# A three-stage language model tower: row gathers spread over the projections of an iteration, and the second value projections exchanged with the last tile of values

### What does this kernel compute?

```python
h = (tok_table[x] + pos_table[arange(512)] + seg_table[cummax(x == 102)]) * sqrt(256)
# attention on n = layernorm(h)
Q, K, V = heads16(n @ wq), heads16(n @ wk), heads16(n @ wv)     # 16 heads of 16
local = softmax(Q K^T / 4 over the last 64 positions) @ V
GQ = heads8(n @ wgq)                                            # 8 heads of 16
GK, GV = 64 means over 8 tokens of n @ wgk, n @ wgv
rem = (softmax(GQ GK^T / 4 over summaries up to the token's own) @ GV) @ r_out_w
h = h + (sigmoid(Q . gl) * local + sigmoid(Q . gr) * heads16(rem)) @ w_out
# experts on layernorm(h): scores against 8 centroids; each expert in turn takes
# the 2048 best tokens that are left; then per expert
r = h[its tokens]
out[its tokens] = r + gelu(layernorm(r) @ w1 + b1) @ w2 + b2
```

### Which lines change?

The indices and segment flags get two buffers each, so that "IDX" can run at the start of the iteration. Each of the four gathers becomes an entry of its own ("GET"), which waits until the matmul task ahead of the next projection ("Q" 0, "K" 0, "Q" 1, "K" 1) is done. The "EMB" entries move one place earlier each. At the end of the list "V" 2, "V" 3 and "RT" 0 move ahead of "S" 9, and "O" 3 moves behind it.

```diff
-        idx_now = sb("idx_now", [P, TS], I32)
-        seg_now = sb("seg_now", [P, TS])
+        idx_now = sb("idx_now", [P, 2, TS], I32)
+        seg_now = sb("seg_now", [P, 2, TS])
...
         ORDER = [
-            ("ET", 0, 1), ("ET", 1, 1), ("ML", 0, 0), ("OUT", 1, -1), ("RO", 0, -1),
-            ("S", 0, 0), ("G", 0, 1), ("RT", 1, -1), ("POOLX", 0, 1),
-            ("S", 1, 0), ("PK", 0, 1), ("Q", 0, 1), ("MT", 0, -1), ("RO", 1, -1), ("EMB", 0, 2),
-            ("S", 2, 0), ("K", 0, 1), ("WO", 0, -1), ("WO", 1, -1), ("MT", 1, -1), ("EMB", 1, 2),
-            ("S", 3, 0), ("Q", 1, 1), ("PV", 0, 1), ("WO", 2, -1), ("WO", 3, -1), ("EMB", 2, 2),
-            ("S", 4, 0), ("K", 1, 1), ("O", 0, 0), ("EMB", 3, 2), ("IDX", 0, 3), ("STATS", 0, 2),
+            ("ET", 0, 1), ("ET", 1, 1), ("ML", 0, 0), ("OUT", 1, -1), ("RO", 0, -1), ("IDX", 0, 3),
+            ("S", 0, 0), ("G", 0, 1), ("RT", 1, -1), ("POOLX", 0, 1), ("EMB", 0, 2),
+            ("S", 1, 0), ("PK", 0, 1), ("GET", 0, 3), ("Q", 0, 1), ("MT", 0, -1), ("RO", 1, -1), ("EMB", 1, 2),
+            ("S", 2, 0), ("GET", 1, 3), ("K", 0, 1), ("WO", 0, -1), ("WO", 1, -1), ("MT", 1, -1), ("EMB", 2, 2),
+            ("S", 3, 0), ("GET", 2, 3), ("Q", 1, 1), ("PV", 0, 1), ("WO", 2, -1), ("WO", 3, -1), ("EMB", 3, 2),
+            ("S", 4, 0), ("GET", 3, 3), ("K", 1, 1), ("O", 0, 0), ("STATS", 0, 2),
             ("S", 5, 1), ("O", 1, 0), ("OUT", 0, 0),
             ("S", 6, 1), ("V", 0, 1), ("V", 1, 1), ("NORM", 0, 2),
             ("S", 7, 1), ("O", 2, 0),
-            ("S", 8, 1), ("O", 3, 0),
-            ("S", 9, 1), ("V", 2, 1), ("V", 3, 1), ("RT", 0, 0), ("SPLIT", 0, 1),
+            ("S", 8, 1), ("V", 2, 1), ("V", 3, 1), ("RT", 0, 0),
+            ("S", 9, 1), ("O", 3, 0), ("SPLIT", 0, 1),
         ]
...
+            def next_task(self, name, k):
+
+                at_ = [x[:2] for x in ORDER].index((name, k))
+                return next(x[:2] for x in ORDER[at_:] if x in self.tasks)
...
-        def gather_rows(pool, bb, t):
+        def gather_rows(pool, bb, par, t, m=None):
             if not (isinstance(bb, int) and bb == 0):
                 pool.wait_ge(s_h0, TS * bb + t - TS + 1)
             pool.wait_ge(s_idx, bb + 1)
+            if m is not None:
+
+                pool.wait_ge(s_misc, m.done(*m.next_task("GET", t)) - 1)
             stand(pool)
...
-                bass.IndirectOffsetOnAxis(idx_now[:, t:t + 1], 0)).then_inc(s_rows[t], 16)
+                bass.IndirectOffsetOnAxis(idx_now[:, par, t:t + 1], 0)).then_inc(s_rows[t], 16)
...
-                    elif name == "IDX":
-                        for t in range(TS):
-                            gather_rows(pool, i + rel, t)
+                    elif name == "GET":
+                        gather_rows(pool, i + rel, (r + rel) % 2, k, m)
...
             elif name == "IDX":
-                if not (isinstance(b, int) and b == 0):
-                    dve.wait_ge(s_h0, TS * b)
+                if not isinstance(b, int) or b > 1:
+                    dve.wait_ge(s_h0, TS * b - TS)
...
-                dve.wait_ge(s_idx, b + 1)
             elif name == "EMB":
                 into = hres[:, (r + rel) % UNROLL, k, 0:D]
+                dve.wait_ge(s_idx, b + 1)
                 dve.wait_ge(s_rows[k], 16 * b + 16)
```

More of the change, by code:

```diff
@@ L580, in _ @@
             for t in range(TS):
-                gather_rows(pool, 0, t)
+                gather_rows(pool, 0, 0, t)
             power0(pool, 0, 0)
             for t in range(TS):
-                gather_rows(pool, 1, t)
+                gather_rows(pool, 1, 1, t)
             def iteration(i, r):
@@ L1064, in chain @@
             dve.wait_ge(s_v, base + CH["n"])
[L1066 to L1070, removed]
         def dve_split(dve, pieces, m_, left, base):
@@ L1118, in dve_item @@
             elif name == "IDX":
-                if not (isinstance(b, int) and b == 0):
-                    dve.wait_ge(s_h0, TS * b)
-                nc.vector.tensor_copy(seg_now[:, :].unsqueeze(2), seg_all[:, :, bass.ds(b, 1)])
-                nc.vector.tensor_copy(idx_now[:, :].unsqueeze(2), idx_all[:, :, bass.ds(b, 1)]).then_inc(s_idx, 1)
-                dve.wait_ge(s_idx, b + 1)
+                if not isinstance(b, int) or b > 1:
+                    dve.wait_ge(s_h0, TS * b - TS)
+                nc.vector.tensor_copy(seg_now[:, par, :].unsqueeze(2), seg_all[:, :, bass.ds(b, 1)])
+                nc.vector.tensor_copy(idx_now[:, par, :].unsqueeze(2), idx_all[:, :, bass.ds(b, 1)]).then_inc(s_idx, 1)
             elif name == "EMB":
                 into = hres[:, (r + rel) % UNROLL, k, 0:D]
+                dve.wait_ge(s_idx, b + 1)
                 dve.wait_ge(s_rows[k], 16 * b + 16)
@@ L1128, in dve_item @@
                                                           in1=P16[:, k, :], op0=ALU.mult, op1=ALU.add), base)
-                nc.vector.scalar_tensor_tensor(out=into, in0=D16[:, :], scalar=seg_now[:, k:k + 1],
+                nc.vector.scalar_tensor_tensor(out=into, in0=D16[:, :], scalar=seg_now[:, par, k:k + 1],
                                                in1=into, op0=ALU.mult, op1=ALU.add).then_inc(s_h0, 1)
@@ L1407, in _ @@
             dve_item(dve, None, -3, 1, "IDX", 0, 3, 0)
+            dve_item(dve, None, -2, 2, "IDX", 0, 3, 0)
             for t in range(TS):
@@ L1411, in _ @@
             dve_item(dve, None, -2, 2, "NORM", 0, 2, 0)
-            dve_item(dve, None, -2, 2, "IDX", 0, 3, 0)
             def iteration(i, r, base=0):
```

### What did one profiled run look like?

One profiled execution on the slowest core, in us unless ns is written; L12 is line 12 of the kernel. 1 busy time (PEld: TensorE's weight loads), 2 busy tenths in 40 slices (PEclk: granted clock), 3 DMA queues, 4 the chain that ended last, 5 costly groups with the idle time before them and its releaser, 6 DMA issues. The chain is left out here.

```text
span 3198.4 us, 82866 instructions
## 1 busy us (share of the span) xinstructions
PE 2834.6 (89%) x32904; PEld 1906.5 (60%) x32904; DVE 1800.0 (56%) x5503; ACT 1091.3 (34%) x1898; POOL 751.2 (23%) x998
## 2 busy tenths in 40 slices
PE   2899989989999989989989999539999999999998
PEld 1566656666666666666666666416666566666666
DVE  4555555555555555555555555577576675666720
ACT  0333233333323323332333333114334343343433
POOL 1012111111211111121112110013443544434443
PEclk9899999899989989998999999759999999999999
DMA  2001000000000000010001000100111101111020
GB/s 65 13 16 27 16 15 22 22 16 15 28 16 15 22 22 15 15 27 18 15 19 25 15 22 9 42 14 27 60 32 61 63 28 63 35 54 64 28 66 27
DMA packets 51568, 93.71 MB, mean 29 GB/s; under 512 B 7980, under 2 KB 36728, under 8 KB 51096
## 3 DMA queue, kind: packets, MB, share of 16 engines
q0 software_dynamic: 18432, 50.36, 5.7%
q1 hardware_dynamic: 32792, 38.52, 3.6%
HBM read 55.29 MB, written 33.55 MB: 28 GB/s over the span
## 5 line engine op out<-in xcount | busy, mean ns | idle before, releaser
L978 PE MATMUL S_ps<-hT,w 128*128 128x512 f32 x1024 | 476.7, 612 | 14.6 <-ACT hT L687 12.1
L991 PE MATMUL O_ps<-w,hid 128*128 128x256 f32 x2048 | 460.3, 379 | 0.0
L991 PEld LDWEIGHTS O_ps<-w,hid 128*128 128x128 f32 x2048 | 383.0, 190 | 62.5 <-issue 15.3
L1095 DVE TENSOR_REDUCE mxL<-S_ps 128x16 f32<-128x2048 f32 x128 | 293.3, 2292 | 182.8 <-PE S_ps L797 182.7
L505 POOL TENSOR_TENSOR dm<-mv 128x2 f32<-128x2 f32 x64 | 18.8, 294 | 1572.4 <-DVE ve L1190 1572.4
L658 ACT ACTIVATE bdV<-M_ps 64x256 f32<-64x256 f32 x256 | 98.9, 386 | 804.3 <-PE M_ps L893 802.7
L625 ACT ACTIVATE PT<-S_ps 128x2048 f32<-128x2048 f32 x128 | 240.4, 1878 | 278.6 <-PE S_ps L765 278.6
L821 PEld LDWEIGHTS O_ps<-bdV,PT 128*64 128x64 f32 x7680 | 294.7, 158 | 65.6 <-issue 62.0
L978 PEld LDWEIGHTS S_ps<-hT,w 128*128 128x128 f32 x1024 | 189.0, 193 | 221.3 <-issue 210.4
L821 PE MATMUL O_ps<-bdV,PT 128*64 128x34 f32 x7680 | 311.6, 243 | 10.4 <-issue 8.1
L698 ACT ACTIVATE hid<-S_ps,b 128x512 f32<-128x512 f32 x256 | 175.3, 687 | 422.6 <-PE S_ps L978 397.7
(11 more groups left out here) (237 smaller groups left out, 4473.4 us busy)
## 6 DMA issues: line engine op xcount, KB each, us to landing
h_rows<-h SPq DMA_DIRECT2D x64, 256.0 KB, 2.1
w<-in_w SPq DMA_DIRECT2D x16, 1024.0 KB, 5.8
rows<-in_tok_table,idx_now POOLq DMA_INDIRECT x128, 3.6
out_rows<-orow,idx_cur POOLq DMA_INDIRECT x128, 2.4
PT<-in_tables SPq DMA_DIRECT2D x1, 1024.0 KB
b<-in_b SPq DMA_DIRECT2D x8, 128.0 KB, 4.7
hrow<-h_rows,idx_next POOLq DMA_INDIRECT x64
hrow<-h_rows,idx_cur POOLq DMA_INDIRECT x64
```

The source lines that it names most:

```text
L978: mm = nc.tensor.matmul(S_ps[:, m % 2, 0:GT * P], w1[:, c, m * P:(m + 1) * P], hT[g % 2][:, c, :], start=c == 0, stop=c == KC - 1)
L991: mm = nc.tensor.matmul(O_ps[:, q % 2, 0:D], hid[:, m, q * P:(q + 1) * P], w2[:, m, :], start=m == 0, stop=m == FC - 1)
L1095: nc.vector.tensor_reduce(mxL[:, k - 6, :], S_ps[:, :, :].rearrange("p g (h n) -> p (g h) n", n=P), AX.X, ALU.max, negate=True).then_inc(s ...
```

### How long did it take before?

| what | value |
|---|---|
| median of three runs | 3187.93 us |
| profiled execution, its time / its span | 3200.23 us / 3198.4 us |
| TensorE matmuls (PE) busy | 2834.6 us, 89% |
| VectorE (DVE) busy | 1800.0 us, 56% |
| ScalarE (ACT) busy | 1091.3 us, 34% |
| GpSimd (POOL) busy | 751.2 us, 23% |
| start of the first and the last matmul of line 780 ("S" 5) | 76.0 and 1978.1 us |
| indirect DMAs for token rows (L488) | 128, 3.6 us from issue to landing |
| granted TensorE clock, mean of the span | 0.933 |

### Faster or slower?

The kernel now needs 5.8% less time.

The kernel after takes 3003.35 us (median of four runs, 3000.47 to 3004.0) against 3188.49 us for the kernel before in the same measurement: a ratio of 0.9418, with a 95% interval from 0.9401 to 0.9434, or 185 us less. The profiled execution took 3003.33 us, with a span of 3001.5 us.

The account below looks back on a forecast made before the run. TensorE was taken to bound the first stage. Stall and clock 252 us, plus exchange 20, less late gathers 48 and VectorE wait 15, gave 209 us off 3187.9: 2979 us, range 2920 to 3065 us.

Parts of the forecast that it names:

- Where the time was lost: In the 32 short matmuls of "S" 5, after the first of four gathers is issued: 4.1 us lost an iteration.
- How the gathers do it: At "S" 5, the gathers' transfers were read as delaying TensorE's own instruction supply, costing 4.1 us.
- Where the gathers may stand: Each gather gets its own slot beside long matmuls, where TensorE needs few instructions; 252 us at stake with the clock.
- The clock: Half clock behind "S" 5: the stage's mean clock of 0.93 was read as 7% lost, 4.3 us an iteration.
- The new wait for VectorE: "S" 7 will wait for VectorE's maximum once "O" 1 runs at full clock: 0.5 us an iteration, 15 us in all.
- What the late gathers give back: Last two gathers come late behind GpSimd's scores, their transfers meeting "S" 4 and "S" 5: 1.6 us an iteration, 48 us.
- The exchange: At the list's end, "O" 3 between value projections and "ET" removes a wait of about 0.7 us, some 20 us in all.

### Why was the prediction right, and which of its steps were not?

The main cause of the 185 us is that the four indirect DMAs of GpSimd no longer follow each other directly. With everything of the change in place but the four gathers in a row again, the kernel took 3175.05 us, 0.9948 of the kernel before, against 0.9418 with the gathers spread; the spreading without the exchange at the end of the list measured 0.9476.

- **Where the time was lost: right.** The prediction found 4.1 us an iteration inside the 32 short matmuls of "S" 5, where nothing in the profile was waited for, and put it down to the four gathers. In most iterations before these matmuls held TensorE for 5.2 us (3.1 us in those ahead of a return of the loop, where the hold reached on into "O" 1), and they take 1.1 to 1.2 us in all of them now.
- **How the gathers do it: wrong.** The prediction read the stall as the gathers' transfers delaying TensorE's own instruction supply, which projections, with few instructions, would bear. With the four gathers in a row beside exactly such work almost nothing was gained (0.9965, where the exchange alone gives 0.9936). TensorE's projections did run at their usual pace there, but ScalarE stood for 4.3 us and VectorE for 2.0 us with their inputs ready, both going on together 1.1 to 1.2 us after the last issue, and TensorE waited for ScalarE for 108.7 us in all and then ran at half clock. So the hold is not one of TensorE alone. Nor does the trace of the kernel before show a slow transfer of instructions: in the iteration at 1000 us the instruction queue moved its last block between 999 and 1000 us, in 1.0 us, and nothing from 1000 to 1005.4 us, while TensorE stood; a block held back before its start would not show.
- **Where the gathers may stand: wrong.** The prediction counted on the places beside the projections. With the four gathers spread over dense work the kernel kept nearly all of its gain (0.9475, and 17 us of what it lost are one wait for VectorE). What counts is the distance between gathers. At 4.1 us and more between them they did not stop TensorE; two in a row cost it 1.0 us and left the clock up; four in a row, 1.25 us apart, cost 4.1 us and then the clock. The kernel before has one iteration of its own that agrees: at 1684 us the second gather came 3.3 us after the first, and "S" 5 ran through in 1.2 us; only the three that then followed in a row opened gaps, in "O" 1.
- **What in the gathers does it: narrowed, not settled.** Half the bytes in as many rows left the stall as it was (0.9934), so it is not the number of bytes. The same bytes by plain DMAs of SyncE removed it (0.9402), though they ran beside matmuls as dense, 3.5 us earlier in the iteration; so it lies in something that only GpSimd's indirect DMA has. Whether that is its issue, its descriptors, its larger packets or the reading of indexed rows was not tried, nor whether the other engines lack instructions or semaphore events in that time. The Trainium skill, page "DMA: Bandwidth & Descriptors", section "SWDGE vs HWDGE vs iDMA", says that for DMAs of GpSimd a software loop computes the descriptors and writes them to rings in SBUF, and that those of SyncE never touch this path. The two runs agree with a cost that hangs on this path; no run here shows the rings themselves, and the number of rows was 128 in all of them.
- **The clock: right in kind, too large.** The prediction priced the half clock at 4.3 us an iteration, from the mean clock of 0.93 in the stage. Part of that belonged to the return of the loop, where the granted clock stood at 0.58 for 4 us before and after the change alike. From the start of "S" 5 to that of "S" 7 the kernel before took 15.7 us in the iteration at 1000 us and the kernel after takes 9.3 us. Of these 6.4 us, 4.1 are the stall, so the clock gave 2.3 us net of a new wait of 1.16 us, or some 3.4 us by itself.
- **The new wait for VectorE: foreseen, mis-sized.** "S" 7 waits 1.16 us for the row maximum, 33.8 us in all, where 0.5 us an iteration was set down. That is already in the 2.3 us net.
- **What the late gathers give back: wrong.** 48 us were set aside for the third and fourth gather, which do come late, behind GpSimd's scores, and were to meet "S" 4 and "S" 5. They cost nothing: the 32 matmuls of "S" 5 run without a gap 1.5 us after the fourth gather's issue.
- **The exchange: right in size, by two terms that partly cancel.** 20 us were expected, and the kernel before with the exchange alone measured 0.9936, 20 us less. "ET" no longer waits 0.7 us for ScalarE, and from "S" 8 to "ET" an iteration is 0.94 us shorter, which would be 26 to 29 us; the next point takes some of it back.
- **What was missing: the return of the loop.** It now costs more. From "S" 9 to the next "S" 0 the kernel before took 8.1 us, and 12.4 us on average with a return between; the kernel after takes 6.95 and 12.8 us. That is 1.6 us more for each of 6 returns, some 10 us. It came with the exchange: with the exchange alone a return added 5.7 us, with the spreading alone 4.0 us. The Trainium skill, page "Runtime: NRT & Kernel Launch", section "Instruction fetch mechanics", says that a taken branch to a page that isn't at hand must fetch it before execution goes on. The trace agrees as far as it shows: at each return TensorE stands for 3.3 to 3.8 us before and 4.2 to 4.7 us after, with nothing that the profile names to wait for.

The sum for the iteration at 1000 us is 4.1 + 2.3 + 0.9 (the exchange) = 7.3 us, which is the 61.3 us of before less the 54.0 us of after. From the first "S" 5 to the last the two traces differ by 194 us. The twenty full intervals between two "S" 5 without a return give 6.7 to 7.9 us each, 150 us together. The six with a return give 27 us, 4.0 to 4.3 us each but for one: the return costs more now, and the stretch from "S" 5 to "S" 7 ahead of it had mostly been 14.0 to 14.5 us and not 15.7 to 16.3 us. The five others, in the run-in, at 1684 us and in the run-out, where fewer gathers or none stood in a row in front of "S" 5, give 17 us. The spans differ by 196.9 us; the medians by 185 us, as the profiled execution of the kernel before lay 12 us above its median.

That the 209 us of the prediction came near is in part luck: the 48 us set aside for nothing stand against a clock that was priced too high, a new wait put at half its size, dearer returns that were not counted, and a stall counted at its full length in all thirty iterations.

### What carries over to other kernels?

When several engines lose time in one stretch and nothing in the profile was waited for, look for GpSimd issuing indirect DMAs back to back, and set them apart before moving anything else: here 4.1 us between two was enough for TensorE, and 1.25 us was not. Where the rows need no index, a plain DMA of SyncE cost nothing of the kind. A short stall on TensorE is to be priced with the half clock behind it, read between two fixed points of the iteration and not from the mean clock of the stage. To learn whether place or spacing matters, run both crossings: in a row at the quiet place, spread over the busy ones.

### What did the runs show of the hardware that was not expected?

- Four indirect DMAs of 128 rows, issued 1.25 us apart, hold up VectorE, ScalarE and TensorE in short matmuls, whichever has work then, until 0.8 to 1.2 us after the last issue; the length is the same for rows of 512 B and of 1 KB. Projections that TensorE ran meanwhile kept their pace.
- While GpSimd issues a single gather (1.04 us), VectorE can begin late: 0.5 us after its input in the run with the gathers spread over dense work, where 0.1 us is usual.
- A return of the loop costs TensorE 4.3 us in the order of before and 5.9 us in that of after, since the half clock (0.58 over the next 4 us) follows the idle time.
